# Queries transformed in place of keys, values by seven products of quarters, and five weight units prepared during the attention

## The diff under test

W_k is no longer applied to the keys: the scores x (x W_k^T)^T are formed as (x W_k) x^T. The product q = x W_k is evicted by ScalarE and stored to DRAM, read back later and split into halves as the queries, and the split blocks of x stay in SBUF as the keys. The values are formed by seven products of quarters, eight sets (v) of seven products (k) of twelve matmuls, whose sums VectorE adds up; half of the values goes to DRAM and is read back at the start of the attention. Loads of the first stage go to buffers of their own in place of a ring of five. Of the twelve weight units, seven are prepared in the projections and five in the attention (chunks 11 to 7); their stores, by SyncE in the listing of before, are issued by ScalarE.

```diff
+    FOURS = [("x", 0, 0, 0), ("x", 0, 1, 1), ("x", 2, 0, 0), ("x", 2, 1, 1), ("wv", 0, 0, 0), ("wv", 1, 0, 1),
+             ("wv", 2, 0, 0), ("x", 3, 0, 1), ("x", 3, 1, 0), ("wv", 3, 0, 1), ("u", 0, 0, 0), ("u", 1, 0, 1),
+             ("u", 2, 0, 0), ("u", 3, 0, 1), ("s", 2, 0, 0), ("s", 2, 1, 1), ("u", 4, 0, 0), ("s", 1, 0, 1),
+             ("s", 1, 1, 0), ("u", 5, 0, 0), ("u", 6, 0, 0)]
...
+    UNIT_A = {11: 7, 10: 8, 9: 9, 8: 10, 7: 11}
...
+    PRODV = {1: ("11", 0), 2: ("12", 1), 3: (2, 2), 4: ("22", 6), 5: (3, 3), 6: (0, 4), 7: (1, 5)}
+    ORDER_V = (1, 6, 7, 5, 2, 4, 3)
...
+    def operand(t, p, what):
+        if what == "11":
+            return tuple(x[:, p, 0:256] for x in XT[t])
+        if what == "12":
+            return tuple(x[:, p + 4, 0:256] for x in XT[t])
+        if what == "22":
+            return tuple(x[:, p + 4, 256:512] for x in XT[t])
+        return tuple(s[:, what, :] for s in SB[t % 2][p])
+
...
-        def store_unit(u):
-            sy.wait_ge(v_w, u + 1)
-            o, p = unit_out(u), u % 4
-            for h in range(2):
-                dst = wc_d[u // 4, h, :, p * 128:(p + 1) * 128, :].rearrange("m p w -> p m w")
-                sy.dma_start(out=dst, in_=o[h]).then_inc(st_w[UNIT_AT[u]], 16)
+        def load_pieces(u):
+            if u < EARLY + 2:
+                sy.wait_ge(pe_s, first(12) + 4)
+            else:
+                sy.wait_ge(v_w, ku(u) - 1)
+            for k, d in enumerate(unit_of(u)):
+                sy.dma_start(out=WS[u % 2][:, k, :], in_=d).then_inc(ld_u[u % 2], 16)
...
+        for i, cc in enumerate(CC):
+            sy.dma_start(out=FOUR[i // 4][:, i % 4, :], in_=x_rows(0, cc)).then_inc(ld_x0[i] if i < 2 else ld_k[i + 1], 16)
+            load_k(2 * i)
+            load_k(2 * i + 1)
+        for p in range(4):
+            for e in range(2):
...
+            if q in UNIT_A and UNIT_A[q] + 2 < 12:
+                load_pieces(UNIT_A[q] + 2)
...
-        for ss in range(2, 16):
-            kind, h, tt = proj(ss)
-            for cc in range(NCH):
-                if ss < 4:
-                    staged(N["wv"][0] + 8 * (ss - 2) + cc)
-                elif ss % 4 == 0:
-                    staged(N[f"x{tt}"][0] + cc)
-                for j in range(4):
-                    if cc == 0:
-                        te.wait_ge(v_p, 4 * (ss - 2) + j + 1)
-                    x = XP[tt]
-                    if kind == "K":
-                        c = slice((4 * h + j) * 128, (4 * h + j + 1) * 128)
-                        a = (WK[0][:, cc, c], WK[1][:, cc, c])
-                        b = (x[0][:, cc, :], x[1][:, cc, :])
-                    else:
-                        a = tuple(y[:, cc, j * 128:(j + 1) * 128] for y in x)
-                        b = tuple(y[:, cc, h * 512:(h + 1) * 512] for y in WV)
-                    mm = triple(PS[(ss % 2) * 4 + j], a, b, cc == 0, cc == NCH - 1)
-                    if cc == NCH - 1:
-                        mm.then_inc(pe_p, 1)
+        for t in range(1, 4):
+            x = XT[t]
+            for j in range(8):
+                te.wait_ge(a_q, 8 * (t - 1) + j + 1)
+                for i, cc in enumerate(CC):
+                    if j == 0 and i % 2 == 0:
+                        te.wait_ge(v_x, x_done(t, i // 2))
+                    mm = triple(PS[j], wq_at(i, j), (x[0][:, cc, :], x[1][:, cc, :]), i == 0, i == 7)
+                mm.then_inc(pe_p, 1)
+
+        def product_v(v, k):
+
+            t, u = v_block(v), v % 2
+            what, w = PRODV[k]
+            ps, turn = vbank(v, k), vturn(v, k)
+            if k == 2:
+                te.wait_ge(av_u1, v + 1)
+            elif k == 3:
+                te.wait_ge(vv, v_summed(v, 22))
+            elif turn < 8:
+                te.wait_ge(a_q, 24 + turn + 1)
+            else:
+                v_read(te.wait_ge, turn - 8)
+            if v == 0 and k == 1:
+                te.wait_ge(v_wp, WU.index(("wv", 3)) + 1)
+            elif v == 0 and k == 6:
+                te.wait_ge(v_w, WU.index(("wv", 3)) + 1)
+                te.wait_ge(v_sl, 8)
+            elif u == 0 and k == 6:
+                if t > 0:
+                    te.wait_ge(v_sl, 12 if t == 2 else 16)
+                else:
+                    te.wait_ge(ld_s0, 16)
+            c = slice(u * 128, (u + 1) * 128)
+            for p in range(4):
+                a = operand(t, p, what)
+                mm = triple(ps, (a[0][:, c], a[1][:, c]), (WY[w][:, 0, p, :], WY[w][:, 1, p, :]),
+                            p == 0 and k not in (2, 3), p == 3, k in (2, 3))
+            mm.then_inc(pe_v, 1)
+
+        for v in range(8):
+            for k in ORDER_V:
+                product_v(v, k)
 
...
-                                (K[g][0][:, dc, 0:w], K[g][1][:, dc, 0:w]), dc == 0, dc == NCH - 1)
+                                (XT[g][0][:, dc, 0:w], XT[g][1][:, dc, 0:w]), dc == 0, dc == NCH - 1)
...
+        def low_plain(k):
+            ve.wait_ge(a_w, k + 1)
+            for ab, hi, lo in plain_parts(k):
+                ins = minus(lo, hi, span(pieces(k), ab))
+            ins.then_inc(v_wp, 1)
+
+        def t_sums(k):
+
+            ve.wait_ge(a_w, k + 1)
+            ve.wait_ge(v_wp, k + 1)
+            b11, b21, b22, b12 = (pieces(k)[:, i, :] for i in range(4))
+            ve.tensor_tensor(b11, b12, b11, op=ALU.subtract).then_inc(v_step, 1)
+            ve.tensor_tensor(b12, b22, b12, op=ALU.subtract).then_inc(v_step, 1)
+            done[0] += 2
+            ve.wait_ge(v_step, done[0])
+            step(ve.tensor_tensor(b22, b22, b11, op=ALU.subtract))
+            ve.tensor_tensor(b21, b21, b22, op=ALU.subtract).then_inc(v_ts, 1)
+
+        def low_sums(k):
+            ve.wait_ge(a_t, k + 1)
+            for ab, hi, lo in sums_parts(k):
+                ins = minus(lo, hi, span(pieces(k), ab))
+            ins.then_inc(v_w, 1)
+
...
+        def s_sums(i):
+
+            t, p, kind = s_unit(i)
+            x = x_at(t, p, kind)
+            if kind == "x":
+                ve.wait_ge(v_x, x_done(t, p))
+            else:
+                four_landed(ve.wait_ge, four(kind, t, p // 2))
+            a11, a21, a12, a22 = x[:, 0, 0:256], x[:, 0, 256:512], x[:, 1, 0:256], x[:, 1, 256:512]
+            ve.tensor_tensor(a22, a21, a22, op=ALU.add).then_inc(v_step, 1)
+            ve.tensor_tensor(a21, a11, a21, op=ALU.subtract).then_inc(v_step, 1)
+            done[0] += 2
+            ve.wait_ge(v_step, done[0])
+            step(ve.tensor_tensor(a11, a22, a11, op=ALU.subtract))
+            ve.tensor_tensor(a12, a12, a11, op=ALU.subtract).then_inc(v_xs, 1)
+
...
+        def vu2(v):
+            ve.wait_ge(pe_v, v_made(v, 6))
+            ve.wait_ge(av_u1, v + 1)
+            if v > 0:
+                ve.wait_ge(vv, v_summed(v - 1, 12))
+            add_v(QSN[1], QSN[0], vbank(v, 6), vv)
+
+        def vu3(v):
+            ve.wait_ge(pe_v, v_made(v, 7))
+            ve.wait_ge(vv, v_summed(v, "u2"))
+            add_v(QSN[2], QSN[1], vbank(v, 7), vv)
+
+        def v_sum(v, c):
+            k = {22: 5, 21: 4, 12: 3}[c]
+            o = (22, 21, 12).index(c)
+            if v == 0 and o > 0:
+                ve.wait_ge(st_q[o - 1], 16 * 16)
+            elif v > 0:
+                ve.wait_ge(v_p, 4 * (v - 1) + TIMES_V.index(c) + 1)
+            ve.wait_ge(pe_v, v_made(v, k))
+            ve.wait_ge(vv, v_summed(v, "u3"))
+            add_v(QOUT[o], QSN[1 if c == 12 else 2], vbank(v, k), vv)
+
+        def low_v(v, c):
+            m = 4 * v + TIMES_V.index(c)
+            hi, lo = v_into(m)
+            ve.wait_ge(a_p, m + 1)
+            minus(lo, hi, vbank(v, 2) if c == 11 else QOUT[(22, 21, 12).index(c)]).then_inc(v_p, 1)
+
+        for v in range(8):
+            k = {1: ku(4), 4: ku(5), 5: ku(6)}.get(v)
+            i = {2: 12, 3: 14}.get(v)
+            if v > 0:
+                low_v(v - 1, 12)
+            else:
+                low_s(8)
+                low_s(9)
+            if k is not None:
+                low_plain(k)
+            if i is not None:
+                s_sums(i)
+                s_sums(i + 1)
+            vu2(v)
+            if k is not None:
+                t_sums(k)
+            if i is not None:
+                low_s(i)
+            vu3(v)
+            v_sum(v, 22)
+            if i is not None:
+                low_s(i + 1)
+            low_v(v, 22)
+            if k is not None:
+                low_sums(k)
+            if v == 0:
+                low_s(10)
+                low_s(11)
+            elif v == 6:
+                low_st(*half_of("xq3", 0, 4))
+            low_v(v, 11)
+            if v == 6:
+                low_st(*half_of("xq3", 4, 8))
+            v_sum(v, 21)
+            low_v(v, 21)
+            v_sum(v, 12)
+        low_v(7, 12)
...
+                    if q in UNIT_A:
+                        low_plain(ku(UNIT_A[q]))
+                        t_sums(ku(UNIT_A[q]))
+                if i == 1 and q in UNIT_A:
```

(233 more changed lines are left out.)

555 lines of the change are left out of this document (314 added, 241 removed).

## What the kernel has to compute

```python
kv = x @ W.T                      # W is [2048, 1024]: W_k over W_v
K, V = kv[..., :d], kv[..., d:]
scores = einsum('bqd,bkd->bqk', x, K) + causal_mask
x = layernorm(x + x + softmax(scores) @ V)
xr, xk = (mu * x + (1 - mu) * x_prev for mu in (mu_r, mu_k))
out = sigmoid(xr @ W_r.T) * (square(relu(xk @ W_k_ffn.T)) @ W_v_ffn.T)
return layernorm(x + out)
```

## The kernel as it stood

| | us |
|---|---|
| median of 3 runs | 1160.04 |
| all three | 1242.58, 1160.04, 1155.42 |
| profiled execution | 1155.7 |
| its span on the slowest core | 1154.1 |
| TensorE busy in that span | 1141.4 (6143 matmuls) |
| VectorE, ScalarE, GpSimd busy | 609.5, 447.9, 279.7 |

### Profiler output for the unedited kernel

The page is one execution under the profiler, slowest core; times in us unless marked ns, Lnnn a source line. Parts: engine busy times, 40 slices in busy tenths (PEclk is TensorE's granted clock), DMA queues, the critical chain, the costliest instruction groups (busy, mean ns, idle before and its releaser), DMA issues.

```text
span 1154.1 us, 18363 instructions; the slowest of 8 cores (1151.5 to 1154.1 us)
## 1 busy us (share of the span) xinstructions
PE 1141.4 (99%) x6143; PEld 599.4 (52%) x6143; DVE 609.5 (53%) x907; ACT 447.9 (39%) x737; POOL 279.7 (24%) x354
## 2 busy tenths in 40 slices
PE   9999999999999999999999999999999999999996
PEld 3444444444444455454454557888874444444442
DVE  4556455642353233454323467776666665576864
ACT  4444233331232021222211334666564452346664
POOL 0000000000000011122111235532333334279882
PEclk9999999999999999999999999999999999999998
DMA  7555366662253161476656665776446654677662
GB/s 186 152 169 186 89 200 201 201 174 101 77 162 96 21 114 57 118 176 157 148 121 170 178 183 152 226 210 195 139 130 184 190 175 127 176 226 216 241 222 89
DMA packets 141932, 182.77 MB, mean 158 GB/s; under 512 B 44048, under 2 KB 95504, under 8 KB 141840
## 3 DMA queue, kind: packets, MB, share of 16 engines
q1 hardware_dynamic: 134512, 155.92, 47.3%
q0 software_dynamic: 7328, 25.69, 7.5%
HBM read 108.18 MB, written 64.49 MB: 150 GB/s over the span
## 4 chain that ended last, share of the span: by engine, by line
PE 91%; POOL 3%; DVE 2%; DMA 2%; issue 1%; ACT 0%; DVEq 0%; POOLq 0%; SPq 0%; ACTq 0%
PE ps L736 25%; PE ps L737 25%; PE ps L738 25%; PE ps L904 3%; PE ps L903 3%; PE ps L905 3%; PE ps L906 3%; PE ps L902 3%; PE ps L907 3%; DMA TP<-ka 1%; PE ps L825 1%; POOL X L684 1%; POOL SU L669 1%; POOL SU L670 1%; DMA STG<-x 0%
## 5 line engine op out<-in xcount | busy, mean ns | idle before, releaser
L669 POOL TENSOR_TENSOR SU<-TP 128x256 f32<-128x256 f32 x48 | 42.5, 885 | 181.2 <-DVE TP L1084 135.9
L1143 DVE TENSOR_TENSOR OUT<-SN,ps 128x512 f32<-128x512 f32 x94 | 64.0, 681 | 35.8 <-PE ps L738 34.7
L637 POOL DMA_DIRECT2D Z<-xtok x16 | 8.9, 555 | 289.2 <-PE ps L738 288.3
L1143 DVE TENSOR_TENSOR SN<-SN,ps 128x512 f32<-128x512 f32 x72 | 49.2, 683 | 36.6 <-PE ps L738 35.7
L706 POOL DMA_DIRECT2D x1t<-XTS x32 | 24.5, 767 | 173.7 <-ACT XTS L1349 172.9
L1333 ACT ACTIVATE PROB<-ps,NEGM 128x512 f32<-128x512 f32 (+3 forms) x36 | 22.6, 633 | 102.8 <-DVE NEGM L1036 102.8
L1349 ACT COPY XTS<-ps 128x512 f32<-128x512 f32 x32 | 18.4, 585 | 111.4 <-PE ps L825 111.4
L1068 DVE SCALAR_TENSOR_TENSOR Z<-ps,RZ,Z 128x512 f32<-128x512 f32 x16 | 12.0, 749 | 73.8 <-PE ps L907 71.7
L1455 ACT ACTIVATE OUT<-OUT 128x512 f32<-128x512 f32 x32 | 20.1, 628 | 62.7 <-DVE OUT L1143 62.7
L670 POOL TENSOR_TENSOR SU<-TP 128x256 f32<-128x256 f32 x48 | 42.1, 877 | 6.9
L684 POOL TENSOR_TENSOR X<-X,RR 128x512 f32<-128x512 f32 x30 | 40.8, 1373 | 11.1 <-DVE RR L1185 11.0
(11 more groups left out here) (449 smaller groups left out, 3502.4 us busy)
## 6 DMA issues: line engine op xcount, KB each, us to landing
STG<-x1t SPq DMA_DIRECT2D x64, 256.5 KB, 5.0
STG<-x SPq DMA_DIRECT2D x56, 256.0 KB, 5.5
WA<-wc SPq DMA_DIRECT2D x28, 512.0 KB, 6.9
Z<-xtok POOLq DMA_DIRECT2D x16, 512.0 KB, 4.7
x<-Z POOLq DMA_DIRECT2D x16, 512.0 KB, 4.9
x1t<-XTS POOLq DMA_DIRECT2D x32, 256.0 KB, 2.8
ka<-OUT SPq DMA_DIRECT2D x32, 256.0 KB, 3.3
r<-OUT SPq DMA_DIRECT2D x32, 256.0 KB, 3.0
```

Of the source, the lines that this page charges most:

```text
L669: step(gp.tensor_tensor(s1, a21, a22, op=ALU.add))
L1143: ve.tensor_tensor(out, a, ps, op=ALU.add).then_inc(count, 1)
```

## On the chip

The kernel now needs 4.0% more time.

The kernel became slower. Its median is 1201.9 us (1201.16 to 1205.87 in 4 runs) against times of before near 1155.5 us; the ratio is 1.0395 with a 95% interval of [1.0354, 1.0436].

What follows compares the result with a forecast made beforehand. TensorE was taken as the bound, with no idle time after its start, so the number of matmuls counts: 1155.5 - 20.6 + 4 (2 start, 2 attention) = 1139 us, 8 times in 10 between 1133 and 1152.

Steps and rivals of the forecast that it cites:

- The gain: On TensorE's path in the projections: 96 fewer matmuls (values 672 instead of 768) at 0.215 us each save 20.6 us.
- The start: Second block of x, wanted whole after TensorE's first 192 matmuls at about 50 us: 0 to 4 us lost, say 2.
- The values' sums: VectorE per 84-matmul product set (18 us): sums and low halves 6.2 us, three sets 7.6 us more for weight units; fits.
- The attention: Five weight units moved there, 7.6 us more VectorE work per 20 to 30 us chunk; softmax may be held up, 2 us in all.
- The strongest way to slower: Moved units delay softmax 10 us in each of five chunks, start 5: 1190 us; slower by over 2% given 0.06.

## Looking back

### Why the prediction was wrong

The forecast was 1139 us, no change beyond 2%; the kernel took 1201.9 us, 3.95% more than before.

**The main cause.** The change puts four weight units between the evictions of q in ScalarE's order and gives the first seven units a single output buffer. A unit's cycle on ScalarE, from its first cast to that of the next unit, became 20.3 us: in 8 to 9 us of it the store that frees the buffer lands, and the rest is the exchange of casts and sums with VectorE, two evictions of q and the start of the issue of the stores (3.3 to 3.7 us in all, most of it while the store lands). Two evictions of q stand in a cycle, and TensorE makes two tiles in 10.4 us. So the eight PSUM banks fill and TensorE waits 35.2 us for ScalarE: 23.7 us for evictions, and 11.5 us for the first copy of the values' stage, which stands behind them. With the same work, but the stores of each unit's plain pieces (the cast pieces without the sums) sent before its sums are cast, the kernel took 1179.96 us, 22 us less; with the wait for the buffer taken away it took 1181.32 us, 20.6 us less. From there, with the four units' casts and sums cut to 2 columns, or with the stores issued by GpSimd, or with both, it took 1170.06, 1170.69 and 1169.66 us: 11 us less again, which either edit gives and the two together do not give twice. The second loss is the attention: with its five units left out but for their stores the kernel took 1186.71 us, 15.2 us less, and its attention was back at 358.5 us.

**The gain.** The prediction took 96 matmuls at 0.215 us, 20.6 us, off TensorE's path. The count was right: the trace after has 96 fewer weight loads. With the first four units cut short, the buffer wait and the attention's units away and GpSimd issuing, three cores ended at 1139 to 1140 us, and their projections 12.4 to 14.4 us earlier than before. So most of the gain was there and was lost elsewhere; no run shows the whole 20.6 us.

**The start.** It allowed 2 us for the second block of x, wanted whole when the first block's matmuls end. TensorE waited 0.4 us for it.

**The values' sums, the step that failed.** The prediction added VectorE's work for one set of the values' products, 6.2 us, and 7.6 us more for three sets that carry a weight unit, against 18 us of TensorE, and said that this fits. As a sum of busy times it does: in the values' stage proper TensorE waited 1.2 us for those sums. But the step looked only at busy time, only at VectorE, and only at the three units inside the sets. The four units between the evictions of q were not priced, and neither was what ScalarE must wait for in its order: in the kernel before, the first six units alternated between two buffers and there were about four tiles to evict for each unit; after, four units in a row have two tiles each, and one buffer with stores that take 8 to 9 us to land stands ahead of every pair of evictions. The spacing alone was not tried; with the buffer's wait gone and ScalarE issuing the cycle was still 14.4 us against 10.4. The Trainium skill, page "TensorE: Matmul & The Clock Gate", section "Architectural detail: the array is 16× 32×32, not 1× 128×128", says that the queues of ScalarE and VectorE are strictly first in, first out. The trace agrees: finished tiles lie in PSUM while ScalarE does no work for 10.64 and 10.99 us ahead of a cast.

**The attention.** Here the mechanism was named and its size was wrong: 2 us were allowed for five units on in-order queues, and it lost 18.7 us on the profiled core (11.1 to 18.7 us on the eight), 15.2 us of the kernel's time with the units left out. The busy time was priced well, 7.6 us a unit on VectorE where the trace has 6.8: VectorE was busy 174.7 us in this stage against 142.5 before, less than half of it. What was missed is a wait. The longest one of ScalarE there is for the transposes of the probabilities, 43.1 us between 600 and 760 us; their median landing was 10.3 us between 600 and 680 us against 5.2 us without the units. That TensorE's loss runs through them is read from the trace; no run changed the transposes alone.

**The strongest way to slower** that it named had 10 us in each of five chunks of the attention and 5 at the start, 1190 us. The time came out beyond it, by another place: two thirds of the loss (44.6 of 66.1 us on the slowest core, against the count of matmuls) were in the projections.

**The clock added to it.** Behind the waits TensorE ran slower: between 150 and 250 us the mean granted clock, as a share of full speed, was 0.83. Just after the wait of 11.5 us it was 0.53 from 226 to 230 us and 1.00 from 231 to 235 us; matmuls that start 0.22 us apart at the upper level (2.4 GHz) start 0.43 us apart at the lower (1.2 GHz):

```profile
225.10 0.49 ACT QSN L1691
225.73 0.58 PE ps L957
226.31 0.43 PE ps L958
...
230.04 0.22 PE ps L958
```

These are lines of the chain that ended last. Between 150 and 250 us TensorE loaded weights 268 times and was busy 64.3 us, where 268 x 0.215 = 57.6 us; the difference, 6.7 us, is an estimate of what the clock cost. The waits of 35.2 us and this make 41.9 of the 44.6 us lost in the projections.

**The issue of the stores by ScalarE** was not priced in the prediction. Moved to GpSimd with nothing else changed the kernel took 1199.65 us, no difference that the intervals show; moved with the buffer wait away it took 1170.69 in place of 1181.32 us. It is in the path once the longer wait is gone. The Trainium skill, page "DMA: Bandwidth & Descriptors", section "Issuing engines are not separate DMA queues", says that DMAs of all issuers run on the same 16 engines, and that spreading them saves only the issuing engine's time. The runs agree as far as they go: the 10.6 us are less than the 14.5 us that the four units' issues took ScalarE with the buffer wait away, and with the four units short the issuer made no difference (1170.06 and 1169.66 us), while ScalarE waited 34.7 us in place of 22.7 for its stores of q to land.

**What stays open.** With the buffer wait gone, the first four units short, the attention's units reduced to their stores and GpSimd issuing, the slowest core still needed 1152 to 1158 us while the fastest ended at 1139.4, so 13 to 19 us of the 63 us between forecast and result have no shown cause. They lie in the projections: these end between 325.2 and 334.6 us on the eight cores, where 339.8 less the 20.6 us is 319.2, and the attention takes 358.5 us on all. TensorE's longest wait there is the one at the start of the values' stage, 3.9 to 10.1 us. It ends behind the evictions of q, which go to two buffers in turn and wait for their stores to land (24.3 to 34.7 us of ScalarE's time, in 10 or 11 waits). The prediction did not price this pair of buffers, and no run gave q a third one or sent less traffic; which of the two holds the rest is not known. In the attention the loads of pieces and the casts and sums were left out together, so their shares are not known.

### What to carry to other kernels

A unit of side work that fits by busy time can still stop the engine that matters, if an eviction stands behind it in an in-order queue: price the cycle from cast to cast, with the landing of the store that frees its buffer, against the time in which TensorE fills the tiles evicted in that cycle. With one buffer, send each part of a store as soon as it is written; here that gave about half of the projections' loss back with the same work. And when removing a cost shows nothing, remove the wait in front of it and try again.

### What the runs showed of the hardware

The four stores of a unit cost ScalarE 3.3 to 3.7 us to issue in the changed kernel, and up to 7.2 us with the four units short, where the DMA engines were 0.90 busy between 130 and 180 us. Stores of q issued by the same engine between them then took 9.8 us to land in place of 2.2 (medians, 130 to 200 us), and still 6.6 us when GpSimd issued the units' stores. The transposes of the probabilities took 7.0 to 10.3 us to land beside five units' loads and engine work and 4.1 to 5.5 us without them (medians of the eight cores, 600 to 680 us). In one kernel with equal work on all cores the spans differed by 11 us (1139.4 to 1150.3), where those of before differed by 2.6 us.
